# Layer norm and group sums by 32-column matmuls in a transformer block on eight cores; quantized weights passed as bytes

**Profile.** How to read it: one execution, slowest core, us unless ns; L and a number is a source line. 1 busy time by engine, 2 the same in 40 slices (tenths; PEclk the granted TensorE clock), 3 DMA queues, 4 the chain that set the end, 5 groups by cost and what they waited for, 6 DMA issues and landing times.

```text
span 4297.9 us, 54349 instructions; the slowest of 8 cores (4231.4 to 4297.9 us)
## 1 busy us (share of the span) xinstructions
PE 4187.7 (97%) x19140; PEld 1869.2 (43%) x19140; DVE 2949.9 (69%) x3499; ACT 560.3 (13%) x950; POOL 288.1 (7%) x389
## 2 busy tenths in 40 slices
PE   6999999999999999999999999999989999899999
PEld 1444444444444444444444444444434444344444
DVE  6142002778888888888888888888855667577776
ACT  0000102231111111111111111111101111111111
POOL 0000000020000000000000000000000101011000
PEclk8999999999999999999999999999988999999999
DMA  8834445373545554454555454455476688788875
GB/s 133 127 59 69 79 79 98 98 254 97 141 130 134 143 147 128 138 137 130 136 143 145 128 138 138 128 138 145 128 224 164 162 205 196 196 200 183 223 198 134
DMA packets 139400, 620.51 MB, mean 144 GB/s; under 512 B 15712, under 2 KB 22144, under 8 KB 105344
## 3 DMA queue, kind: packets, MB, share of 16 engines
q0 software_dynamic: 56624, 240.18, 29.1%
q1 hardware_dynamic: 78480, 337.42, 25.3%
q10 hardware_dynamic: 4032, 39.45, 3.0%
HBM read 510.56 MB, written 173.54 MB: 159 GB/s over the span
## 4 chain that ended last, share of the span: by engine, by line
PE 91%; DMA 4%; DVE 3%; issue 1%; ACT 0%; POOL 0%; DVEq 0%; SPq 0%; ACTq 0%; POOLq 0%
PE bank L1290 48%; PE bank L1385 22%; PE bank L1112 8%; PE bank L1135 5%; PE bank L1296 2%; PE bank L1173 1%; PE bank L1271 1%; DMA op<-op_scr 1%; DMA dstg<-dq 1%; PE bank L1210 1%; PE bank L1098 1%; DMA x<-xin 1%; PE bank L1392 1%; PE bank L1095 1%; DMA xo<-xin 0%
## 5 line engine op out<-in xcount | busy, mean ns | idle before, releaser
L1290 PE MATMUL bank<-t,wsl 128*128 128x512 bf16 x5504 | 1245.4, 379 | 4.7 <-DVE s L611 3.8
L1385 PE MATMUL bank<-op,dsl 128*128 128x512 bf16 x4816 | 1090.2, 389 | 38.2 <-DVE out L803 18.1
L1290 PE MATMUL bank<-b,wsl 128*128 128x512 bf16 x4128 | 919.0, 379 | 0.9 <-ACT s L988 0.9
L1290 PEld LDWEIGHTS bank<-t,wsl 128*128 128x128 bf16 x5504 | 538.7, 98 | 655.5 <-issue 7.3
L1385 PEld LDWEIGHTS bank<-op,dsl 128*128 128x128 bf16 x4816 | 479.4, 100 | 637.4 <-issue 145.1
L1290 PEld LDWEIGHTS bank<-b,wsl 128*128 128x128 bf16 x4128 | 403.9, 98 | 488.2 <-issue 1.4
L458 DVE SCALAR_TENSOR_TENSOR wsl<-stg,sz 128x2048 bf16<-128x2048 uint16 x258 | 582.4, 2284 | 0.3 <-issue 0.3
L1112 PE MATMUL bank<-x,w_bf 128*128 128x512 bf16 x1536 | 358.2, 389 | 21.8 <-DVE x L389 16.6
L650 DVE SCALAR_TENSOR_TENSOR dsl<-dstg,ds 128x1408 bf16<-128x1408 uint16 (+2 forms) x240 | 297.1, 1271 | 24.2 <-DMA dstg<-dq 24.2
L1043 ACT ACTIVATE out<-bank 128x512 f32<-128x512 f32 x256 | 152.5, 597 | 994.5 <-PE bank L1385 930.4
L1112 PEld LDWEIGHTS bank<-x,w_bf 128*128 128x128 bf16 x1536 | 150.6, 98 | 226.2 <-issue 55.2
(11 more groups left out here) (152 smaller groups left out, 3092.9 us busy)
## 6 DMA issues: line engine op xcount, KB each, us to landing
stg<-guq SPq DMA_DIRECT2D x172, 1024.0 KB, 7.7
dstg<-dq SPq DMA_DIRECT2D x96, 704.0 KB, 6.9
y<-out POOLq DMA_DIRECT2D x128, 512.0 KB, 6.7
op_scr<-hao POOLq DMA_DIRECT2D x43, 1024.0 KB, 8.9
hs_scr<-hao POOLq DMA_DIRECT2D x84, 512.0 KB, 8.1
w_bf<-wqkv POOLq DMA_DIRECT2D x40, 1024.0 KB, 10.1
op<-op_scr ACTq DMA_DIRECT2D x21, 1408.0 KB, 12.7
sz<-gusz SPq DMA_DIRECT2D x86, 256.0 KB, 3.7
```

The lines of the kernel that those rows point to most:

```text
L1290: last = e.matmul(out=bank[:], lhsT=wslot(m, u)[:, j * 128:(j + 1) * 128], rhs=b[:, j * 512:(j + 1) * 512], start=(start and j == 0), stop ...
L1385: last = e.matmul(out=bank[:], lhsT=dslot(m, u)[:, j * 128:(j + 1) * 128], rhs=b[:, j * 512:(j + 1) * 512], start=(start and j == 0), stop ...
```

**Timings so far.**

| | before |
|---|---|
| time, median of 3 runs (range) | 4268.25 us (4262.28 to 4641.64) |
| profiled execution: its own time; span of the slowest core | 4299.38 us; 4297.9 us (cores 4231.4 to 4297.9) |
| TensorE busy | 4187.7 us, 97% |
| VectorE busy | 2949.9 us, 69% |
| ScalarE / GpSimd busy | 560.3 us, 13% / 288.1 us, 7% |
| bytes moved by DMA | 620.51 MB |
| sum matmuls of the first norm (two kinds, 128 each) | 379 to 395 ns each on the engine, pipelined |
| dequantization, 128x2048 uint16 to bf16, x344 | 2284 ns each |
| TensorE idle, waiting for VectorE's normalized chunk (L389) | 16.6 us |
| TensorE idle, waiting for VectorE's sum s (L611) | 3.8 us, once |
| TensorE idle in the down product: for VectorE's out (L803), for op by DMA, for dsl (L650) | 18.1, 11.0 and 8.3 us |
| gate/up stage, 1500 to 2000 us: TensorE, VectorE busy; DMA share | 500.00, 421.91 us; 0.50 |

**Computes.**

```
x: (4, 2048, 4096) f32                       # d = 1024, one head
ln(x)  = (x - mean) / sqrt(var + 1e-5)       # over the 4096 features
q,k,v  = split(ln(x) @ Wqkv + bqkv)
x      = x + softmax(q k^T / sqrt(d)) v @ Wo + bo
W      = (q4 - zero) * scale                 # q4 in 0..15, groups of 128 inputs; gate, up, down
x      = x + (silu(ln(x) @ Wg^T) * (ln(x) @ Wu^T)) @ Wd^T     # 11008 inner features
```

**Patch.** The sums of chunks 2 and 3 use only 32 columns of ones, with four tiles of features placed on the four column groups of the array; each leaves a partial sum on 32 partitions of one bank. VectorE splits a bank of partial sums into a bf16 head and rest, and two full matmuls with 1/32 add them up. VectorE squares four tiles in one instruction, squares both late chunks ahead of both norms, and normalizes them afterwards. The second norm's squares and the group sums are done in the same way, with ScalarE making the head and VectorE the rest; some operations at the start of the gate/up stage stand in another order. The quantized weights lie in DRAM and in SBUF as uint8 instead of uint16. Chunks 0 and 1 are summed as before.

```diff
-    d_gu = dram("guq", [NIC, 2, 128, 4096], U16, "ExternalInput")
+    d_gu = dram("guq", [NIC, 2, 128, 4096], U8, "ExternalInput")
     d_gusz = dram("gusz", [NPR, 2, 128, 512], F32, "ExternalInput")
-    d_dq = dram("dq", [4, 16, 2, 128, 22 * 128], U16, "ExternalInput")
+    d_dq = dram("dq", [4, 16, 2, 128, 22 * 128], U8, "ExternalInput")
...
+        s_x4 = [at(f"xsq4_{i}", 4 * i, 4 * 512, BF16) for i in range(2)]
+        s_th, s_tl = ([at(f"ln_{n}{i}", 8 + 2 * k + i, 512, BF16) for i in range(2)] for k, n in enumerate(("th", "tl")))
+        s_o32 = at("ones_32nd", 12, 128, BF16)
+        s_rstd, s_mr = ([at(f"{n}{i}", 130 + k - 2 * i, 512, BF16) for i in range(2)]
+                        for k, n in enumerate(("ln_rstd", "ln_mr")))
...
+        s_r1q = [at(f"r1q{i}", 152 + i if i < 4 else 164 + i, 512, BF16) for i in range(8)]
+        s_hi = [at(f"part_hi{i}", 172 + i, 512, BF16) for i in range(2)]
+        s_lo = [at(f"part_lo{i}", 174 + i, 512, BF16) for i in range(2)]
...
+            def ln_squares4(c):
+                for i in range(8):
+                    r = 8 * (c - 2) + i
+                    if i % 2 == 0:
+                        e.wait_ge(ld_x[c][i // 2], 16)
+                    if r >= 2:
+                        e.wait_ge(t_x4, r - 1)
+                    xq = s_x[c][:, i * 2048:(i + 1) * 2048]
+                    e.tensor_mul(out=s_x4[r % 2][:], in0=xq, in1=xq).then_inc(v_x4, 1)
+
+            def split_sums(c):
+                e.wait_ge(t_x4, 8 * (c - 1))
+                if c == 3:
+                    e.wait_ge(t_s, 2 * NHC + 1)
+                for k in range(2):
+                    e.tensor_copy(out=s_th[k][:], in_=bk[4 + k][:]).then_inc(v_th, 1)
+                e.wait_ge(v_th, 4 * (c - 2) + 2)
+                for k in range(2):
+                    e.tensor_tensor(out=s_tl[k][:], in0=bk[4 + k][:], in1=s_th[k][:],
+                                    op=ALU.subtract).then_inc(v_th, 1)
+
+            def ln_chain(c):
+                s1, s2 = (bk[4], bk[5]) if c == 0 else (bk[6], bk[7])
+                rstd, mr = s_rstd[c // 3], s_mr[c // 3]
                 e.wait_ge(a_ln, 2 * c + 1)
                 e.scalar_tensor_tensor(out=s_st[:], in0=s2[:], scalar=1.0 / H, in1=s_st[:],
                                        op0=ALU.mult, op1=ALU.subtract).then_inc(v_ln, 1)
                 e.wait_ge(a_ln, 2 * c + 2)
                 e.reciprocal(out=s_st[:], in_=s_st[:]).then_inc(v_ln, 1)
                 e.wait_ge(v_ln, 4 * c + 2)
-                if c >= 1:
+                if c in (1, 2):
                     e.wait_ge(v_xn, NHC * c)
-                e.tensor_copy(out=s_rstd[:], in_=s_st[:]).then_inc(v_ln, 1)
-                e.scalar_tensor_tensor(out=s_mr[:], in0=s1[:], scalar=1.0 / H, in1=s_st[:],
+                if c == 3:
+                    e.wait_ge(st_mu, 32)
+                e.tensor_copy(out=rstd[:], in_=s_st[:]).then_inc(v_ln, 1)
+                e.scalar_tensor_tensor(out=mr[:], in0=s1[:], scalar=1.0 / H, in1=s_st[:],
                                        op0=ALU.mult, op1=ALU.mult).then_inc(v_ln, 1)
                 e.wait_ge(v_ln, 4 * c + 4)
+
+            def ln_norm(c):
                 for j in range(NHC + 1):
                     if j < NHC:
                         xc = s_x[c][:, j * 512:(j + 1) * 512]
-                        e.tensor_mul(out=xc, in0=xc, in1=s_rstd[:]).then_inc(v_nm, 1)
+                        e.tensor_mul(out=xc, in0=xc, in1=s_rstd[c // 3][:]).then_inc(v_nm, 1)
                     if j >= 1:
                         xc = s_x[c][:, (j - 1) * 512:j * 512]
                         e.wait_ge(v_nm, c * NHC + j)
-                        e.tensor_sub(out=xc, in0=xc, in1=s_mr[:]).then_inc(v_xn, 1)
-
+                        e.tensor_sub(out=xc, in0=xc, in1=s_mr[c // 3][:]).then_inc(v_xn, 1)
+
+            for c in range(2):
+                ln_squares(c)
+                ln_chain(c)
+                ln_norm(c)
+            ln_squares4(2)
+            split_sums(2)
+            ln_squares4(3)
+            split_sums(3)
+            ln_chain(2)
+            ln_chain(3)
+            ln_norm(2)
+            ln_norm(3)
...
+            def part_rest(k, g, bank, by):
+                e.wait_ge(a_hi, k + 1)
+                e.scalar_tensor_tensor(out=s_lo[g][:], in0=bank[:], scalar=by, in1=s_hi[g][:],
+                                       op0=ALU.mult, op1=ALU.subtract).then_inc(v_lo, 1)
 
             def sum_t(out, a, b, i):
...
-                if n == 37:
+                if n == 38:
+                    part_rest(0, 0, bk[6], 1.0 / 32.0)
+                if n == 44:
                     rstd(0)
+                if n == 56:
+                    part_rest(1, 1, bk[5], -1.0)
                 if n in (50, 53):
                     e.wait_ge(v_n2, 48)
                     sum_t(s_t1, s_b12, s_b11, (n - 50) // 3)
 
             make_s2(0)
+            part_rest(2, 0, bk[7], 1.0 / 32.0)
+            part_rest(3, 1, bk[5], -1.0)
...
-                if w == 9:
+                if w == 14:
                     ln_root(2)
-                if w == 14:
+                if w == 15:
...
             def ln2_root(t):
-                e.wait_ge(t_st, NHC * (t + 1))
-                e.activation(out=s_r[t][:], in_=bk[6 + t][:], func=AF.Sqrt, bias=s_eps[:, 0:1],
+                e.wait_ge(t_tt, (1, 3)[t])
+                e.activation(out=s_r[t][:], in_=bk[5 - t][:], func=AF.Sqrt, bias=s_eps[:, 0:1],
                              scale=1.0 / H).then_inc(a_l2, 1)
+
+            def part_head(k, g, bank, by):
+                if k >= 2:
+                    e.wait_ge(t_tt, k - 1)
+                e.activation(out=s_hi[g][:], in_=bank[:], func=AF.Identity, bias=0.0, scale=by).then_inc(a_hi, 1)
 
             for n in range(2 * NHC):
                 t, j = n // NHC, n % NHC
                 e.wait_ge(v_n2, n + 1)
-                if n >= 4:
-                    e.wait_ge(t_st, n - 3)
+                if n >= 8:
+                    e.wait_ge(t_st, n // 4 - 1)
                 xn = ((s_b11, s_b21), (s_b12, s_b22))[t][j // 16]
-                e.activation(out=s_r1q[n % 4][:], in_=xn[:, (j % 16) * 512:(j % 16 + 1) * 512], func=AF.Square,
+                e.activation(out=s_r1q[n % 8][:], in_=xn[:, (j % 16) * 512:(j % 16 + 1) * 512], func=AF.Square,
                              bias=0.0, scale=1.0).then_inc(a_sq, 1)
                 if n == 36:
+                    e.wait_ge(t_st, 8)
+                    part_head(0, 0, bk[6], 1.0 / 32.0)
+                if n == 41:
                     ln2_root(0)
+                if n == 52:
+                    e.wait_ge(t_gp, 1)
+                    part_head(1, 1, bk[5], -1.0)
+                if n == 60:
+                    e.wait_ge(t_tt, 2)
+                    e.activation(out=s_xh1[:], in_=bk[6][:], func=AF.Identity, bias=0.0, scale=1.0).then_inc(a_xg, 1)
+                    e.activation(out=s_xf1[:], in_=bk[6][:], func=AF.Identity, bias=0.0, scale=1.0).then_inc(a_xg, 1)
+            e.wait_ge(t_st, 16)
+            part_head(2, 0, bk[7], 1.0 / 32.0)
+            e.wait_ge(t_gp, 2)
+            part_head(3, 1, bk[5], -1.0)
             ln2_root(1)
-
-
-            e.wait_ge(t_xg, 1)
-            e.activation(out=s_xh1[:], in_=bk[6][:], func=AF.Identity, bias=0.0, scale=1.0).then_inc(a_xg, 1)
-            e.activation(out=s_xf1[:], in_=bk[6][:], func=AF.Identity, bias=0.0, scale=1.0).then_inc(a_xg, 1)
 
 
...
+            def ln_sums4(c, i0, i1):
+                if c == 2 and i0 == 0:
+                    e.wait_ge(v_cst, 3)
+                    e.wait_ge(v_ln, 4)
+                    e.wait_ge(a_mu, 1)
+                if c == 3 and i0 == 0:
+                    e.wait_ge(v_th, 4)
+                for i in range(i0, i1):
+                    r = 8 * (c - 2) + i
+                    if i % 2 == 0:
+                        e.wait_ge(ld_x[c][i // 2], 16)
+                    for q in range(4):
+                        e.matmul(out=bk[4][32 * q:32 * (q + 1), :], lhsT=s_ones[:, 0:32],
+                                 rhs=s_x[c][:, (4 * i + q) * 512:(4 * i + q + 1) * 512],
+                                 start=(i == 0), stop=(i == 7), tile_position=(0, 32 * q))
+                    e.wait_ge(v_x4, r + 1)
+                    for q in range(4):
+                        last = e.matmul(out=bk[5][32 * q:32 * (q + 1), :], lhsT=s_ones[:, 0:32],
+                                        rhs=s_x4[r % 2][:, q * 512:(q + 1) * 512],
+                                        start=(i == 0), stop=(i == 7), tile_position=(0, 32 * q))
+                    last.then_inc(t_x4, 1)
+
+            def ln_totals(c):
+                e.wait_ge(v_ln, 4 * c)
+                if c == 2:
+                    e.wait_ge(a_mu, 2)
+                e.wait_ge(v_th, 4 * (c - 1))
+                for k in range(2):
+                    e.matmul(out=bk[6 + k][:], lhsT=s_o32[:], rhs=s_th[k][:], start=True, stop=False)
```

(121 more changed lines are left out.)

**Outcome.** The edit saved 0.84% of the run time.

| | before | after |
|---|---|---|
| ratio of the times, 95% interval | 1 | 0.9916 (0.9887 to 0.9944) |
| lowest of 19 runs each | 4261.76 us | 4217.68 us |
| profiled execution: its own time; slowest core | 4299.38; 4297.9 us | 4218.67; 4217.1 us (cores 4204.1 to 4217.1) |
| TensorE / VectorE busy | 4187.7 / 2949.9 us | 4120.3 / 2948.8 us |
| bytes moved by DMA | 620.51 MB | 485.24 MB |

The median of all 19 runs after is 4276.0 us, above the 4268.25 of before, because it mixes in executions in which a die ran at a lower clock; of the nine runs after that the ratio uses, five lie from 4217.68 to 4221.75 us and four, in which two or four cores still had a granted clock of 0.976 to 0.982, from 4242.3 to 4260.2. The ratio puts the gain at 0.84% of about 4264 us, 36 us; lowest against lowest it is 44 us. The profiled execution before was not a typical one: it lies 31 us above the median.

The account below looks back on a forecast made before the run. TensorE, 97% busy, was taken to bound the kernel nearly everywhere. First norm 19, second norm 10 and bytes 12 us sum to 41 us off 4268, giving 4227 us, range 4196 to 4254.

Parts of the forecast that it names:

- 19 us for the sums of the late chunks in the first norm: First layer norm: eight gaps between weight blocks cost 32 us; with 32-column matmuls sharing the array, 19 us go.
- 10 us for the second norm and group sums: Second layer norm: 64 sums and the first 32 group sums fall from 21 us to about 8; about 10 saved.
- 12 us for the halved weight bytes: Down product: half the weight bytes shorten the stall at its start and smaller stalls, put at 12 us.
- The gap was put at 1.3 us: First norm, between weight blocks: four slots of about 0.216 us plus drains and small weight loads, say 1.3 us.
- A wait of 1 us: First norm: about 1 us of wait for the last norm chain, its reciprocal standing right before the v products.
- The totals of both chunks: First norm: adding up the partial sums was charged 1.7 us against the saving.
- VectorE gives back some 3 us: about 10 stay: Second norm: VectorE, near 80% busy there, takes some 3 us of the saved matmul time, leaving about 10.
- bring almost nothing: Last 32 group sums, 8.75 us: almost no gain, as VectorE's operand sums start then and TensorE already waited 3.8 us.
- the smaller ones: Smaller stalls than the one starting the down product; half the weight bytes should shorten them too, within the 12 us.
- The clock loss behind it: Down product, after its first stall: granted clock of 0.81 for over 100 us, on two cores only, and may stay.
- The strongest rival: Gate/up stage: dequantization reading bytes at half rate stretches each 25.04 us step by about 5, some 4700 us; over 2% slower: 0.03.
- The milder rival: 32-column tiles run one after another, leaving only added totals and drains, 4275 us; no chance of its own given.

**Why the prediction was right, and what was wrong in its terms.**

The forecast of 4227 us (4196 to 4254), 41 us off, came from three terms: 19 us for the sums of the late chunks in the first norm, 10 us for the second norm and group sums, 12 us for the halved weight bytes. Measured separately they are 26 us (by the interval 19 to 34), none, and 17 us (10 to 23). The measured ratio of 0.9916 means about 36 us, lowest run against lowest 44 us, and with the second norm's part put back the ratio was 0.9903, 41 us. That the sum came so near is luck: a term that does not exist stood in for two that were put low.

**The main cause: the late chunks' sums of the first norm.** With only this part changed the ratio was 0.9938 (0.9921 to 0.9955), 26 us. In the traces, the stretch from the first of these sums to the v products fell from 159.63 to 134.85 us, 24.8 us, within 0.1 us the same on every core. The mechanism is the predicted one, four 32-column matmuls on the four column groups at once: a gap between two weight blocks fell from 4.03 to 1.07 us, eight times 2.96 or 23.7 us. By the trace the term of 19 us was put 6 us low, for four reasons. The gap was put at 1.3 us instead of 1.07: 1.8 us over the eight. A wait of 1 us was added for the last norm chain, which now stands right before the v products; the trace has 0.07 and 0.02 us of idle time there, since four other products run first. The totals of both chunks were charged in full, 1.7 us, but those of the second stand where TensorE waited 0.93 us before (second row), so that only 0.9 us count. And stalls were missed that were there before, 1.9 us (core 3):

```profile
323.54 0.38 PE L1098 MATMUL bank<-xsq,ones 128*128 128x512 bf16 x1 [0.38 <-DVE xsq L369]
358.05 2.32 PE L1135 MATMUL bank<-w_bf,x 128*128 128x512 bf16 x10 [0.93 <-ACT k_own L888]
```

The first row is the small one. For the large one, VectorE used to normalize chunk 2 before it squared chunk 3, and the chain of waits of the kernel before (core 3) ran over it for some 20 us:

```profile
262.62 0.61 DVE ln_mr L379
...
264.33 0.42 DVE x L385
265.00 0.42 DVE x L385
...
283.79 0.42 DVE x L385
284.80 0.43 DVE xsq L369
289.33 13.83 PE bank L1112 x64
```

The blocks that start at 238.31 and 289.33 us are 51.0 us apart, where two steps of 17.86 us and one block without sums, 13.83 us, make 49.6: the chain over VectorE cost 1.5 us of TensorE's time. In the changed kernel, which squares both late chunks ahead of both norms, neither wait is there. The sum is 23.7 - 0.9 + 1.5 + 0.4 = 24.7 us, where the traces have 24.8. The Trainium skill, in "TensorE: Matmul & The Clock Gate", section "Why this matters for your kernels", states 2.38 times for three tiles of 32 columns by 512. Here the measurement goes further: in a row of such groups, four take the time of one, 0.215 us. The Trainium skill, in "TensorEngine Tiling (Array Packing)", section "Key Properties", states that a change of tiling mode drains the engine; the trace agrees and prices it: 0.33 instead of 0.22 us for the first group of four, and 0.09 us more on the block behind.

**The second norm and its group sums: predicted 10 us, measured none.** The forecast took 21 us of sum matmuls down to 8 and let VectorE take 3 of the 13 back. The step that failed is this last one, "VectorE gives back some 3 us: about 10 stay": the other engines and the transfers took back all of it. The 13 us were high too: in the loop of the output projection TensorE's work fell by 7.8 us (core 5). With this part put back to full-width matmuls, and everything else left changed, the kernel took 0.9903 of the time before, no more than with the whole change (0.9916), and from the v products to c6, the last product of weight block 0 in the gate/up stage, the cores took 644.5 us on average against 644.2. TensorE did 12.7 us less work in the 190 us around it and idled 12.7 us more. Where it went, by TensorE's waits on core 5 (whole change, then with the second part put back): for VectorE's sum s 8.3 against 3.8 us, for ScalarE's squares 5.4 against 2.7, for the root before the group sums 3.7 against 0.9, and 2.5 for two waits that are new, for the rests (1.4) and for a weight tile (1.1). Three things stand behind them; how the loss divides among them was not measured:

- The loop of the output projection moves 0.5 MB for each tile of 128 features, at 250 GB/s. With the second part put back VectorE waited for no store and no load in it, only 18.2 us for TensorE (core 5). In the whole change it did wait for them:

```profile
DVE r1c L590 <- DMA y<-r1c: 8.1, 10, 2.4
DVE r1c L590 <- PE bank L1386: 7.1, 10, 1.9
DVE r1c L590 <- DMA xo<-xin: 2.2, 1, 2.2
```

  With stores of an eighth of the size the loop took 128.9 us on this core instead of 135.0, and 4.5 us less on the average core. So the stores kept 4 to 6 us. Whether small stores would shorten the loop with the second part put back as well was not tried.
- The split sums bring round trips: ScalarE makes a head, VectorE the rest, TensorE the total, ScalarE the root, and each waits for the one before. TensorE stood 3.7 us before the group sums for the root alone.
- Behind the loop VectorE works through one queue of operand sums, weights and a reciprocal, up to the sum s that c6 needs. In the whole change (first three rows, core 5) it has no gap but starts behind two rests, for which VectorE waited 3.5 us; with the second part put back it starts sooner and waits 2.56 us for the group sums:

```profile
944.89 0.69 DVE L576 SCALAR_TENSOR_TENSOR part_lo<-bank,part_hi 128x512 bf16<-128x512 f32 x1 [2.47 <-ACT part_hi L1012]
945.62 4.49 DVE L581 TENSOR_TENSOR t<-b,b 128x4096 bf16<-128x4096 bf16 x2
...
980.29 0.68 DVE L669 TENSOR_TENSOR s<-bank,s 128x512 f32<-128x512 f32 x1
```

```profile
939.58 4.49 DVE L574 TENSOR_TENSOR t<-b,b 128x4096 bf16<-128x4096 bf16 x2 [1.11 <-DMA y<-r1c]
948.43 4.49 DVE L574 TENSOR_TENSOR t<-b,t 128x4096 bf16<-128x4096 bf16 x2 [2.56 <-PE bank L1330]
...
977.12 0.68 DVE L656 TENSOR_TENSOR s<-bank,s 128x512 f32<-128x512 f32 x1
```

  The group sums took 5.4 us less (3.35 against 8.75 us), and c6 waited 4.5 us longer. That the last group sums "bring almost nothing" was predicted, for this reason. The same reason holds for everything that TensorE saves in the loop unless VectorE's queue behind it also starts sooner.

**The bytes: predicted 12 us, measured 17, and mostly elsewhere.** With the weights as uint8 alone the ratio was 0.996 (0.9945 to 0.9976). The prediction put the gain on a shorter stall at the start of the down product "and the smaller ones", and left open whether the clock loss behind it, to 0.81 for over 100 us on two cores of the profile, would go. The large stall hardly moved: TensorE's wait there was 7.0 us before and 5.5 with bytes alone, as the mean of eight cores. The clock loss was no part of the gain either: eleven timed runs of the kernel before, from 4257.9 to 4264.6 us, have no core under a clock of 0.987, where the two cores of the profile have 0.980 and 0.981, and that execution was 31 us above the median. It is the smaller stalls that shrank, and on the long cores alone: halved bytes bring the cores together. Before, cores ended between 4228 and 4263 us, with bytes alone between 4230 and 4245; the fastest gained nothing, and the metric is the slowest. The waits for operand loads in the down product were 1.8 to 14.9 us over the cores before and 1.6 to 3.9 with bytes (7.1 to 14.5 with the first norm's change alone and uint16 weights); on one long core of each trace the main waits together were 26.0 and 17.1. From the v products to c6 bytes gave another 2.9 us on average, which the prediction did not have. Why half the cores are slower than the others with full-size weights, though all run the same program, was not tried.

**The ways to a slower kernel.** The strongest rival, a slower dequantization from bytes, did not come. It takes 2285 ns from uint8 and 2284 from uint16, 2048 elements on each partition. The milder rival, 32-column tiles that run one after another, did not come either: four of them take 0.215 us.

**What to carry to other kernels.**

Price a saved matmul by who waits at the end of its stage. Where the next engine's queue is full up to the next rendezvous, or transfers barely keep the pace, less TensorE work turns into waiting; here 12.7 us became nothing, while the same edit in a stage where VectorE was busy 50 of 136 us paid in full. When the metric is the slowest core, compare the spread of the cores first: fewer bytes can be worth 17 us there and nothing on the fastest. Check that the profiled execution is as long as the median before a clock dip in it is costed.

**What the runs showed of the hardware.**

- Four 32-column matmuls of 512 columns on the four column groups run in 0.215 us, as long as one full one; the first group behind full-width matmuls takes 0.33 us.
- VectorE's scalar_tensor_tensor runs at the same speed from uint8 as from uint16 (2285 and 2284 ns).
- A VectorE memset of 128x2048 bf16 took 1.76 us, the dequantization of the same tile 2.28.
- Eight cores with the same program and nearly the same clock (0.987 to 0.991) ended 20 to 32 us apart with weights as uint16, and 10 to 15 us apart with the bytes alone and with bytes and the first norm; behind the start of the down product core 5 moved 199 GB/s in the first case and 154 to 155 in the others.
